# Masked graph attention with a routed FFN: other places in SBUF, and another order around the end of a block

### What does this kernel compute?

```python
def _L0_gnn_ref(neuron_states, adjacency, Wq, Wk, Wv):
    q, k, v = neuron_states @ Wq.T, neuron_states @ Wk.T, neuron_states @ Wv.T
    mask = adjacency.T
    scores = jnp.where(mask, q @ k.T, NEG)
    attn = jnp.where(mask, jax.nn.softmax(scores, axis=1), 0.0)
    return attn @ v

x = x + _L0_gnn_ref(_layernorm(x), adj, Wq, Wk, Wv)
# router: softmax over E = 64, top 2, at most 256 tokens of each expert;
# all experts share w1 (1024 x 256) and w2 (256 x 1024)
h = gelu(layernorm(x) @ w1.T + b1); y = h @ w2.T + b2
x = x + y * (sum of the kept gates of the token)
```

### What does the change do?

Three things are changed at once. First, wv_lo, rwT, wv_hi and b1_sb (2048, 1024, 2064 and 32 bytes in each partition) now lie ahead of ring, pT, qT and a in SBUF, which moves all of these up, the moving operands pT and qT from even to odd multiples of 64 bytes; the stationary xnT and xn stay at even ones. The stationary hT of the FFN's second product goes up by 64 bytes; its moving operand w2T stays. Second, the product with Wv (`attention`) runs in steps 5 and 7 in place of 4 and 6, and what follows on it a step later too; the sums (sums_hi, sums_lo, keep_first, add_second) are made in step 2 or, on GpSimd, ahead of the probabilities of step 3, and on VectorE behind the mask of step 2 in place of at the start of step 3. Third, the turning of the block's maximum is put at other places around the border of two blocks.

```diff
--- before.py
+++ after.py
@@ -69,6 +69,10 @@
         xnT_lo = sb("xnT_lo", [P, KC, N], F32R)
         xn_hi = sb("xn_hi", [P, TILES, D], F32R)
         xn_lo = sb("xn_lo", [P, TILES, D], F32R)
+        wv_lo = sb("wv_lo", [P, KC, D], F32R)
+        rwT = sb("rwT", [P, KC, 2 * E], F32R)
+        wv_hi = sb("wv_hi", [P, KC, VW], F32R)
+        b1_sb = sb("b1_sb", [P, FT], F32)
         ring = sb("ring", [P, RING * W], F32)
         pT_hi = sb("pT_hi", [P, 3, W], F32R)
         pT_lo = sb("pT_lo", [P, 3, W], F32R)
@@ -80,14 +84,11 @@
         b2_sb = sb("b2_sb", [P, D], F32)
         a_hi = sb("a_hi", [P, KC, D], F32R)
         a_lo = sb("a_lo", [P, KC, D], F32R)
-        wv_hi = sb("wv_hi", [P, KC, VW], F32R)
-        wv_lo = sb("wv_lo", [P, KC, D], F32R)
         o_sb = sb("o_sb", [P, KC * Q], F32)
         oT_lo = sb("oT_lo", [P, KC * Q], F32R)
         r_sb = sb("r_sb", [P, 2 * KC * B], F32R)
         x1 = sb("x1", [P, 2, 2, D], F32)
         xhat = sb("xhat", [P, 2, D], F32)
-        rwT = sb("rwT", [P, KC, 2 * E], F32R)
         ident = sb("ident", [P, P], F32)
         before = sb("before", [P, P], BF16)
         ones = sb("ones", [P, P], BF16)
@@ -112,7 +113,6 @@
         picked = sb("picked", [P, ROUTE, E], BF16)
         queue = sb("queue", [P, E], F32)
         best = sb("best", [P, 6, ROUTE], F32)
-        b1_sb = sb("b1_sb", [P, FT], F32)
 
         def slot(g):
             return ring[:, (g % RING) * W:(g % RING + 1) * W]
@@ -154,7 +154,7 @@
         w1T = [s[:, 0, 0:KC * F].rearrange("p (k f) -> p k f", k=KC) for s in (xnT_hi, xnT_lo)]
         w2T = [s[:, 1, 0:FT * D].rearrange("p (f d) -> p f d", f=FT) for s in (xnT_hi, xnT_lo)]
         pair_slot = [s.rearrange("p (f d) -> p f d", f=2) for s in [slot(ALL + i) for i in range(3)] + [shift_sb[:]]]
-        hT_hi, hT_lo = (s[:].rearrange("p t d -> p (t d)")[:, 0:FT * B].rearrange("p (f b) -> p f b", f=FT)
+        hT_hi, hT_lo = (s[:].rearrange("p t d -> p (t d)")[:, 16:16 + FT * B].rearrange("p (f b) -> p f b", f=FT)
                         for s in (xn_hi, xn_lo))
         y_sb = block_max[:].rearrange("p (t d) -> p t d", t=2)
 
@@ -568,7 +568,9 @@
                 b, u = divmod(s, UNITS)
                 if s % 4 == 0 and 3 + s // 4 < len(NORMS):
                     group_norm(3 + s // 4)
-                if u == 7 and group_in(b) is not None:
+                if u == 3 and b % 2 == 1 and b >= 3:
+                    sums_lo((b - 3) // 2)
+                if u == 8 and group_in(b) is not None:
                     second_norm(group_in(b))
                 ahead = s - SHIFT_AT + 1
                 if 0 <= ahead < ALL and ahead % UNITS in pool_shifts(ahead // UNITS):
@@ -584,8 +586,6 @@
                     wv_rest()
                 if s in W1_LO_AT:
                     w1_lo(W1_LO_AT.index(s))
-                if u == 3 and b % 2 == 1 and b >= 3:
-                    sums_lo((b - 3) // 2)
                 if b == HALVES and u in (8, 10, 12):
                     w2_lo(u // 2 - 4)
 
@@ -806,33 +806,37 @@
                 boundary = u == 0 and b % 2 == 0 and 0 < b < HALVES
                 if boundary:
                     values(s - DEPTH)
+                    turn_max(b - 1)
                 if s < ALL:
                     scores(s)
                 if s % 2 == 0 and 3 + s // 2 < UNITS:
                     prep_turn(3 + s // 2)
-                if u == 0 and 1 <= b <= HALVES:
+                if u == 0 and b % 2 == 1 and b < HALVES:
                     turn_max(b - 1)
+                if s == ALL + 1:
+                    hidden(0, 0)
                 if u == 1 and 1 <= b <= HALVES:
                     spread_max(b - 1)
-                if g is not None and g % 2 == 0 and u in (4, 6):
+                if g is not None and g % 2 == 0 and u in (5, 7):
                     for t in range(2):
-                        attention(g + (u == 6), t)
+                        attention(g + (u == 7), t)
                 if b % 2 == 1 and b < WIDE and u == 10:
                     queries(b, 0)
                 if b % 2 == 1 and b < WIDE - 1 and u == 12:
                     queries(b, 1)
-                if u == 9 and g is not None:
+                if u == 10 and g is not None:
                     turn_xhat(g)
                 if u == 12 and g is not None:
                     logits(g)
                 if s == ALL + 3:
-                    hidden(0, 0)
                     hidden(0, 1)
                 i, at = batch_in(b)
                 if u == 0 and i is not None and at == 2:
                     ranks(i)
                 if s >= DEPTH and not boundary:
                     values(s - DEPTH)
+                if s == ALL:
+                    turn_max(b - 1)
 
             for s in range(ALL + UNITS):
                 if s == 5:
@@ -1010,7 +1014,7 @@
                         query_hi((b + 1) // 2, 1)
                 if u == 2 and b % 2 == 0 and 2 <= b <= WIDE:
                     scale_first(b // 2 - 1)
-                if u == 3 and b % 2 == 1 and b >= 3:
+                if u == 2 and b % 2 == 1 and b >= 3:
                     sums_hi((b - 3) // 2)
                 if s % 2 == 0:
                     for m in (8 + s, 9 + s):
@@ -1028,9 +1032,9 @@
                 if s == TILES + 3:
                     act.wait_ge(wv_moved, 1)
                     copy(wv_hi[:, :, 0:D], wv_nat).then_inc(wv_hi_out, 1)
-                if u == 7 and group_in(b) is not None:
+                if u == 8 and group_in(b) is not None:
                     normalise(group_in(b))
-                if u == 10 and group_in(b) is not None:
+                if u == 11 and group_in(b) is not None:
                     router_hi(group_in(b))
                 i, at = batch_in(b)
                 if u == 7 and i is not None and at == 0:
@@ -1433,36 +1437,39 @@
             def step(s):
                 b, u = divmod(s, UNITS)
                 c = group_in(b)
-                if u == 3 and b % 2 == 0 and 2 <= b <= WIDE:
-                    keep_first(b // 2 - 1)
-                if u == 3 and b % 2 == 1 and b >= 3:
-                    add_second((b - 3) // 2)
-                if c is not None and c % 2 == 0 and u in (5, 7):
-                    residual(c + (u == 7))
+                if c is not None and c % 2 == 0 and u in (6, 8):
+                    residual(c + (u == 8))
                 if u == 2 and b % 2 == 0 and 2 <= b <= WIDE:
                     drop(b // 2 - 1)
                 if s % 2 == 1 and 3 + s // 2 < UNITS:
                     prep_lo(3 + s // 2)
+                if u == 0 and b % 2 == 0 and 1 <= b <= HALVES:
+                    maximum(b - 1)
                 if s < ALL:
                     mask(s)
+                if u == 2 and b % 2 == 0 and 2 <= b <= WIDE:
+                    keep_first(b // 2 - 1)
+                if u == 2 and b % 2 == 1 and b >= 3:
+                    add_second((b - 3) // 2)
                 if u == 12 and b % 2 == 1 and b < WIDE:
+                    keep_max(s)
                     query_lo((b + 1) // 2, 0)
                     if b < WIDE - 1:
                         query_lo((b + 1) // 2, 1)
-                if u == 0 and 1 <= b <= HALVES:
+                if u == 0 and b % 2 == 1:
                     maximum(b - 1)
                 h = s - SHIFT_AT
                 if 0 <= h < ALL and h % UNITS not in pool_shifts(h // UNITS):
                     shift(h)
-                if s < ALL and (u >= 1 or b % 2 == 1):
+                if s < ALL and (1 <= u < 12 or u == 0 and b % 2 == 1 or u == 12 and (b % 2 == 0 or b >= WIDE)):
                     keep_max(s)
                 if u == 2 and 1 <= b < HALVES:
                     copy_shift(b - 1)
-                if u == 6 and c is not None:
+                if u == 7 and c is not None:
                     moments(c)
                 if split_on_dve(h - 1):
                     probs_lo(h - 1)
-                if u == 10 and c is not None:
+                if u == 11 and c is not None:
                     router_lo(c)
                 if u == 12 and c is not None:
                     take_logits(c)
```

### What does the profiler show before the change?

The page is one execution under the profiler, slowest core; times in us unless marked ns, Lnnn a source line. Parts: engine busy times, 40 slices in busy tenths (PEclk is TensorE's granted clock), DMA queues, the critical chain, the costliest instruction groups (busy, mean ns, idle before and its releaser), DMA issues.

```text
span 769.9 us, 11443 instructions
## 1 busy us (share of the span) xinstructions
PE 715.2 (93%) x4056; PEld 620.0 (81%) x4056; DVE 522.1 (68%) x951; ACT 343.9 (45%) x638; POOL 350.2 (45%) x354
## 2 busy tenths in 40 slices
PE   5899999899979999799998989899988899999998
PEld 4678787787868878687877868688878899999998
DVE  4995767558666688577885777766886654554645
ACT  4565344233433444243442434424445855474652
POOL 5868374545655365563745437454666600000000
PEclk9999999899999999999998999999999999999999
DMA  8011110120201102120110201012022623132111
GB/s 259 19 29 30 49 32 27 37 78 17 69 18 55 42 18 69 32 69 14 46 42 31 83 18 53 23 39 95 15 96 83 219 83 110 53 99 83 42 56 42
DMA packets 32056, 45.69 MB, mean 59 GB/s; under 512 B 3968, under 2 KB 17024, under 8 KB 32000
## 3 DMA queue, kind: packets, MB, share of 16 engines
q1 hardware_dynamic: 31184, 44.38, 17.9%
q10 hardware_dynamic: 816, 0.59, 0.2%
HBM read 31.33 MB, written 13.63 MB: 58 GB/s over the span
## 4 chain that ended last, share of the span: by engine, by line
PE 56%; POOL 16%; issue 16%; DVE 10%; ACT 1%; DMA 1%; POOLq 0%; DVEq 0%; ACTq 0%
POOL pT_lo L551 10%; PE attn_ps L611 9%; PE attn_ps L612 8%; PE attn_ps L613 8%; PE score_ps L611 7%; PE score_ps L612 7%; PE score_ps L613 7%; POOL ring L546 2%; POOL oT_lo L541 2%; DVE max_ps L1206 2%; DVE ring L1138 2%; PE qr_ps L735 1%; DVE ring L1240 1%; PE qr_ps L737 1%; PE qr_ps L736 1%
## 5 line engine op out<-in xcount | busy, mean ns | idle before, releaser
L551 POOL TENSOR_TENSOR pT_lo<-ring,pT_hi 128x512 fp32r<-128x512 f32 x163 | 211.5, 1302 | 245.3 <-ACT ring L963 245.1
L962 ACT ACTIVATE pT_hi<-ring 128x512 fp32r<-128x512 f32 x169 | 106.3, 629 | 276.7 <-DVE ring L1240 242.6
L1138 DVE SCALAR_TENSOR_TENSOR ring<-edges_sb,score_ps 128x512 f32<-128x512 uint8 x169 | 115.4, 683 | 107.4 <-PE score_ps L613 105.3
L611 PE MATMUL score_ps<-qT_hi,xnT_hi 128*128 128x512 f32 (+1 forms) x468 | 168.1, 359 | 4.1 <-DVE ring L1138 3.0
L613 PE MATMUL score_ps<-qT_hi,xnT_lo 128*128 128x512 f32 (+1 forms) x468 | 166.2, 355 | 0.0
L612 PE MATMUL score_ps<-qT_lo,xnT_hi 128*128 128x512 f32 (+1 forms) x468 | 166.2, 355 | 0.0
L611 PE MATMUL attn_ps<-pT_hi,xn_hi 128*128 128x512 f32 (+1 forms) x364 | 144.0, 396 | 13.1 <-DVE o_sb L1166 6.8
L613 PE MATMUL attn_ps<-pT_hi,xn_lo 128*128 128x512 f32 (+1 forms) x364 | 139.0, 382 | 0.0
L612 PE MATMUL attn_ps<-pT_lo,xn_hi 128*128 128x512 f32 (+1 forms) x364 | 138.8, 381 | 0.0
L611 PEld LDWEIGHTS score_ps<-qT_hi,xnT_hi 128*128 128x128 f32 x468 | 89.1, 190 | 18.7 <-issue 3.0
L963 ACT ACTIVATE ring<-ring 128x512 f32<-128x512 f32 x169 | 104.1, 616 | 0.0
(11 more groups left out here) (186 smaller groups left out, 1080.0 us busy)
## 6 DMA issues: line engine op xcount, KB each, us to landing
edges_sb<-in_edges SPq DMA_DIRECT2D x26, 256.0 KB, 2.7
xhatT_out<-r_sb SPq DMA_DIRECT2D x26, 256.0 KB, 2.3
edges_sb<-in_edges SPq DMA_DIRECT2D x13, 320.0 KB, 2.9
x<-in_x SPq DMA_DIRECT2D x13, 256.0 KB, 3.0
x_out<-x SPq DMA_DIRECT2D x13, 256.0 KB, 2.0
qT_hi<-xhatT_out SPq DMA_DIRECT2D x13, 256.0 KB, 2.8
qT_lo<-xhatT_out SPq DMA_DIRECT2D x13, 256.0 KB, 3.0
ring<-x_out SPq DMA_DIRECT2D x13, 256.0 KB, 5.5
```

Of the source, the lines that this page charges most:

```text
L551: g.tensor_tensor(pT_lo[:, h % 3], slot(h), pT_hi[:, h % 3], ALU.subtract).then_inc(probs_split, 1)
L611: pe.matmul(out_ps, lhs[0], rhs[0], start=start, stop=False)
L962: a.activation(pT_hi[:, h % 3], slot(h), ACT.Exp, scale=1 / TINY).then_inc(exp_hi_out, 1)
L1138: v.scalar_tensor_tensor(out=slot(s), in0=edges_here, scalar=1.0, in1=score_ps[s % 2][:], op0=ALU.subtract, op1=ALU.add).then_inc(masked, 1)
```

### What were the times without the change?

| what | value |
|---|---|
| time, median of 3 | 770.8 us |
| profiled execution: time, span | 771.71 us, 769.9 us |
| TensorE matmuls, busy | 715.2 us (93%) x4056 |
| TensorE weight loads, busy (beside the matmuls) | 620.0 us (81%) x4056 |
| VectorE, busy | 522.1 us (68%) x951 |
| ScalarE, busy | 343.9 us (45%) x638 |
| GpSimd, busy | 350.2 us (45%) x354 |
| mean granted clock of TensorE | 0.98 |

### What did the forecast say?

The prediction took TensorE, 93% busy, to bound the kernel in every stage. From 770.8 us it subtracted 18 for waits and 17 for the stride of matmuls, giving 736 us, range 709 to 757.

### What happened to the run time?

Run time went down by 5.9%.

| | before | after |
|---|---|---|
| time, median | 770.59 us | 724.71 us (724.47 to 725.26) |
| ratio | | 0.9409 [0.9386, 0.9432] |
| span of the profiled execution | 769.9 us | 722.8 us |
| mean granted clock of TensorE | 0.982 | 1.000 |
| TensorE busy | 715.2 us | 697.6 us |

What follows compares the result with a forecast made beforehand.

Steps and rivals of the forecast that it cites:

- TensorE bounds the kernel in every stage, and only fewer waits or a shorter stride help: Whole kernel: TensorE 93% busy, so only fewer waits of TensorE or a shorter stride from matmul to matmul save time.
- Waits: net minus 18 us: TensorE's waits for oT_lo and attn_ps: nearly all of 20.6 us and about half of 10.0 saved, some given back.
- the 20.6 us for the low sums: Six waits of the product with Wv for oT_lo of GpSimd, 20.6 us in all, of which nearly all would go.
- the 10.0 for the freeing of attn_ps: Waits of 6.8 and 3.2 us for two VectorE operations that free attn_ps; about half would go.
- Stride: half of 38 us, minus 17: Some 3,500 matmuls of 512 and 256 columns: new addresses might recover 0.011 us each, 38 us; half taken, minus 17.
- the 0.013 us a matmul: In matmuls of 512 and 256 columns, about 0.013 us each that does not depend on columns and addresses might remove.
- The sum: Whole kernel: 770.8 - 18 - 17 = 736 us; about 753 without any effect of the addresses, 715 with the whole one.
- The way to a slower kernel: At a dozen block ends waits only move, one or two us each, addresses do nothing: about 776 us; chance of slower 0.03.
- A collision of the moving and the stationary reads: In SBUF, each matmul's read and the next one's weight load collide; opposite multiples of 64 bytes might remove about 0.013 us.

### Why the prediction of 736 us was too high, and which of its steps failed

**Main cause.** The order of the work around the end of a block, and not the addresses: with the new order and the old addresses the kernel takes 727.35 us, with the new addresses and the old order 768.24, with both 724.71, with neither 770.59. The order alone is worth 43.2 us. It takes TensorE's waits from 52.1 us to 21.3, which is 30.8, and it ends the stretches at half clock that followed the longest of them; the 12.4 us that are left are the clock's, within the 13.9 us of lost clock of before. The addresses are worth 2.6 to 3 us.

**"TensorE bounds the kernel in every stage, and only fewer waits or a shorter stride help."** The bound is right: the changes of waits and clock account for the measured steps. With the product with Wv a step later and nothing else the kernel took 745.31 us, with the sums early as well 729.73, with the maximum and the FFN's first product moved too 727.35. But the sentence left out the third way, a clock that is granted in full; its mean of 0.98 stood in the profile before. That the lost clock costs time by itself is shown by executions of one program. With only the product with Wv a step later, two at a mean clock of 0.998 took 746.1 and 746.3 us, and two at 1.000 took 744.0 and 744.5. Of twenty further executions of the kernel before, the one at 0.989 took 767.5 us, two at 0.987 took 768.4 and 768.9, and those at 0.982 took 770.9 to 771.9.

**"Waits: net minus 18 us."** This is the step that failed, in size. It took nearly all of the 20.6 us for the low sums, half of the 10.0 for the freeing of attn_ps, and gave some back. Measured, all 20.6 went, 9.4 of the 10.0 as well, and little came back: the 2.5 us of sums that GpSimd now makes ahead of its probabilities leave 2.4 us of waits for these probabilities (1.2 before). The third part of the change, the maximum's new places, had no term and no reason given for having none; together with the FFN's first product, which came two steps earlier, it gave 2.4 us. Waits alone are 30.3 us less. And the five longest, 3.7 us each, cost more than their length: the granted clock fell to 1.2 GHz, and matmuls of 512 columns then start 0.43 us apart instead of 0.23. With one more such drop, behind a wait of 2.21 us for o_sb, that is up to another 13.9 us, named nowhere in the prediction. Together the order was worth 43 us instead of 18.

By the Trainium skill, "TensorE: Matmul & The Clock Gate", section "What's actually happening", the throttled clock is the default state and activity releases it, with 1.2 and 2.4 GHz as the two levels. The trace agrees on the two levels and on the way back: 0.60 and 0.55 of full speed on the mean of the two stretches of 4 us around and after the end of a wait of 3.69 us, with 0.43 us from one matmul of 512 columns to the next, and 1.00 in the stretch behind them, with 0.23 us. That the throttled clock is the default no run here shows; the trace before has a granted clock of 1.00 in its first 8 us, in which TensorE was busy for 0.3.

**"Stride: half of 38 us, minus 17."** This step failed too, in the other direction. Half of 38 is 19, and the sum used 17. Measured, the addresses give 2.6 us with the new order (727.35 to 724.71) and 3.0 with the old one. The prediction subtracted two strides of the kernel before (0.2267 us at 512 columns, 0.120 at 256) and took the 0.013 us a matmul that was left as one part that doesn't depend on columns and that addresses may take away from both kinds. The subtraction is right, the reading is not borne out: the new addresses shorten only the stride of 256 columns (0.1200 to 0.1157 us) and lengthen that of 512 (0.2283 to 0.2298), and the same subtraction then leaves 0.002 us. From the strides, 1,560 matmuls of 256 columns give 6.7 us and 1,872 of 512 cost 2.8, net 3.9, a little above what was measured. The forecast gave both kinds the same gain.

**The sum.** The two errors, 25 us too little for the order and 14 too much for the addresses, cancel in part, so that 724.7 falls within 709 to 757: that the time lies in the range is in part luck. Taken by its own bounds, the prediction would have put the kernel without any effect of the addresses at 753 us, and it took 727.35.

**The way to a slower kernel** (the waits only move) did not come about. The new waits are small: in the changed kernel 1.2 us more for probabilities of GpSimd, 0.9 for the router's operand and 0.9 for the transpose's; they came with the order and not with the addresses, as the kernel with the new order and the old addresses has 1.4, 0.9 and 0.7.

**What stays open** is the mechanism behind the addresses. 64 bytes alone bring the changed kernel's strides and time (724.77 us), and the even multiple 64 bytes above the changed kernel's places costs 7.7 us against it, so the odd multiple helps in both comparisons. But two layouts that are both even differ by 5.1 us (727.35 and 732.41; 0.2282 and 0.2326 us at 512 columns). So whether the multiple is odd or even is not all that counts. A collision of the moving and the stationary reads is a guess that fits, not shown. By the Trainium skill, "TensorE: Matmul & The Clock Gate", section "Wait — 56ns, not 53.3ns?", back-to-back matmuls at full clock start N / 2.4 GHz + 2.5 ns apart, 215.7 ns at 512 columns; every layout here is above that, 228.2 to 232.6, with a weight load for each matmul, and the measurement decides for this kernel.

### What carries over to other kernels?

A wait of the busiest engine is priced at its length and at the clock behind it: look at the granted clock in the stretches after the longest waits, and take (1 - mean clock) x span as the upper bound of what the disappearance of the waits may give back. Where an engine does a piece of another chain's work in its fixed order, moving the piece one operation ahead and its reader one step back can take the whole wait away: here 20.6 us, for 1.2 us more of waits for the work that was moved back. The relative place of two operands in SBUF is worth a try once a matmul stream is dense, but it should be measured at each matmul size that the kernel has, since one size can lose what the other gains.

### What did the runs show of the hardware?

- The clock went down to half around the end of every wait of 3.7 us (five before the change); matmuls of 512 columns then start 0.43 us apart in place of 0.23. With these waits cut to at most 1.0 us the loss fell from 13.9 us to 1.5. Waits a little above 2 us went either way: a drop came behind one of 2.21 us both before the change and with only the product moved later, while full clock followed one of 2.16 us before the change and, with the new addresses and the old order, waits of 2.19 and 2.38 us. In one and the same program, that with only the product later, two executions of four had a mean clock of 0.998, and two of 1.000. The wait of 2.16 us, in the timeline before, and the stretches around it:

```profile
587.90 0.39 PE L735 MATMUL qr_ps<-wv_hi,r_sb 128*128 128x258 f32 x1 [2.16 <-POOL oT_lo L541]
```

```profile
586.00:590.00 4.00, 2.10 (x17) 2.10 (x18) 0.33 (x2) 1.50 (x3) 3.10 (x3) 1.00 0.00 0
590.00:594.00 4.00, 4.00 (x36) 4.00 (x35) 3.94 (x10) 2.42 (x5) 1.24 (x1) 1.00 0.54 180
```

- The stride of dense fp32r matmuls, each with its own weight load of 128 columns, depends on where the operands lie in SBUF: 0.1157 to 0.1200 us at 256 columns and 0.2282 to 0.2326 at 512, by shifts of 64, 5184 and 5248 bytes. The layout that is best at 256 columns (0.1157) is not the one that is best at 512 (0.2282, with 0.1200 at 256).
